# Two context transpositions at later places in the first attention's TensorE order, in other PSUM banks

### Which function is being tuned?

```python
B, Tx, D = x.shape            # 32, 100, 512
Txf = xf.shape[1]             # 722 context rows of 384 features
q = (x @ Wq + bq).reshape(B, Tx, 16, 32).transpose(0, 2, 1, 3)
k = (xf @ Wk + bk).reshape(B, Txf, 16, 32).transpose(0, 2, 1, 3)
v = (xf @ Wv + bv).reshape(B, Txf, 16, 32).transpose(0, 2, 1, 3)
scores = jnp.einsum('bhqd,bhkd->bhqk', q * SCALE, k)
probs = jax.nn.softmax(scores, axis=-1)
attn = jnp.einsum('bhqk,bhkd->bhqd', probs, v)
...
```

### What does the change do?

The transposition `fill(far, 1)` moves behind the second pair's scores, and `fill(far, 2)` behind the first turned head of that pair and the products of the last group of the batch before. In `PLAN`, `p1` goes to bank 3 and `q1` to bank 0 (from 1 and 3), and `f2` to bank 1 (from 0). ScalarE and VectorE do the copies in an order that matches. Nothing is computed otherwise.

```diff
-            ("p0", 0, 1), ("q0", 0, 0), ("f1", 2, 1), ("f2", 2, 0), ("p1", 0, 1), ("q1", 0, 3),
-            ("w3", -1, 2), ("k2", 1, 3), ("p2", 0, 1), ("q2", 0, 0), ("p3", 0, 1), ("q3", 0, 2),
+            ("p0", 0, 1), ("q0", 0, 0), ("f1", 2, 1), ("p1", 0, 3), ("q1", 0, 0), ("w3", -1, 2),
+            ("f2", 2, 1), ("k2", 1, 3), ("p2", 0, 1), ("q2", 0, 0), ("p3", 0, 1), ("q3", 0, 2),
...
                 fill(far, 0)
                 turn(b, 0)
+
+                score(b, 1)
                 fill(far, 1)
-
-                score(b, 1)
-                fill(far, 2)
                 turn(b, 1)
                 values(prev, 3)
+                fill(far, 2)
                 keys(nxt, 2)
...
                 fill_hi(far, 1)
-                fill_hi(far, 2)
                 turned(b, 1)
                 exp(b, 2)
+                fill_hi(far, 2)
+                exp(b, 3)
                 spread(prev, 3)
-                exp(b, 3)
                 key_hi(nxt, 2)
...
                 fill_lo(far, 0)
+                row_max(b, 2)
                 fill_lo(far, 1)
-                row_max(b, 2)
                 turned(b, 1)
                 row_max(b, 3)
                 fill_lo(far, 2)
```

### What does the profiler show before the change?

The page is one execution under the profiler, slowest core; times in us unless marked ns, Lnnn a source line. Parts: engine busy times, 40 slices in busy tenths (PEclk is TensorE's granted clock), DMA queues, the critical chain, the costliest instruction groups (busy, mean ns, idle before and its releaser), DMA issues.

```text
span 2857.8 us, 62681 instructions
## 1 busy us (share of the span) xinstructions
PE 2759.7 (97%) x24452; PEld 2381.4 (83%) x24452; DVE 1706.3 (60%) x3369; ACT 1595.8 (56%) x3438; POOL 258.0 (9%) x345
## 2 busy tenths in 40 slices
PE   8999999999999999999999988999999999799999
PEld 6978888888888888888888867989898989699998
DVE  4146666666666666666666665563636363666664
ACT  2346666666666666666666653433333433477775
POOL 0000000000000000000000000212222222222222
PEclk9999999999999999999999989999999999899999
DMA  6411111111111010101010123331312232655552
GB/s 216 159 51 47 29 46 29 45 31 37 38 28 48 26 50 26 50 26 50 26 50 26 34 60 91 90 91 52 88 53 78 64 73 72 164 156 157 159 159 63
DMA packets 220877, 202.72 MB, mean 71 GB/s; under 512 B 95697, under 2 KB 190289, under 8 KB 220626
## 3 DMA queue, kind: packets, MB, share of 16 engines
q1 hardware_dynamic: 220626, 199.13, 24.5%
HBM read 159.88 MB, written 39.21 MB: 70 GB/s over the span
## 4 chain that ended last, share of the span: by engine, by line
PE 91%; DVE 4%; issue 2%; ACT 1%; SPq 1%; DMA 1%; POOL 0%; POOLq 0%; DVEq 0%; ACTq 0%
PE a_ps L708 14%; PE a_ps L695 14%; PE a_ps L739 10%; PE t_ring L1318 10%; PE t_acc L1324 9%; PE a_ps L726 6%; PE a_ps L757 5%; PE b_sc L1890 4%; PE b_sc L1867 3%; PE a_ps L680 3%; PE t_ring L1299 2%; PE b_ff L1900 2%; PE b_tp L1855 2%; PE q_pq L424 2%; PE a_ps L760 1%
## 5 line engine op out<-in xcount | busy, mean ns | idle before, releaser
L988 DVE TENSOR_REDUCE a_nmax<-a_ps 100x1 f32<-100x722 f32 x512 | 459.8, 903 | 87.3 <-PE a_ps L726 82.5
L865 ACT ACTIVATE a_pr<-a_ps,a_nmax 100x722 f32<-100x722 f32 x512 | 440.4, 861 | 22.5 <-DVE a_nmax L988 17.4
L708 PE MATMUL a_ps<-wv_hl,a_cT 128*128 128x512 f32 (+1 forms) x1728 | 437.2, 400 | 0.0
L996 DVE COPY a_pT<-a_ps 128x300 f32<-128x300 f32 x512 | 239.5, 468 | 230.6 <-PE a_ps L739 227.4
L739 PE MATMUL a_ps<-ident,a_pr 100*128 100x100 f32 (+1 forms) x3072 | 362.0, 254 | 8.0 <-ACT a_pr L865 2.7
L708 PEld LDWEIGHTS a_ps<-wv_hl,a_cT 128*128 128x128 f32 (+1 forms) x1728 | 304.1, 182 | 71.5 <-issue 0.3
L739 PEld LDWEIGHTS a_ps<-ident,a_pr 100*128 100x128 f32 (+1 forms) x3072 | 290.8, 139 | 67.1 <-issue 55.0
L856 ACT ACTIVATE a_pT<-a_ps 128x300 f32<-128x300 f32 x512 | 216.0, 422 | 186.8 <-PE a_ps L739 184.7
L1318 PE MATMUL t_ring<-t_zT,t_w 128*128 128x320 f32 x1920 | 295.8, 309 | 0.1
L1318 PEld LDWEIGHTS t_ring<-t_zT,t_w 128*128 128x128 f32 x1920 | 289.1, 189 | 6.3 <-issue 0.5
L1324 PE MATMUL t_acc<-t_w,t_h_hl 128*128 128x512 f32 x1200 | 285.7, 390 | 0.0
(11 more groups left out here) (158 smaller groups left out, 3819.6 us busy)
## 6 DMA issues: line engine op xcount, KB each, us to landing
cn<-in_ctx_dram SPq DMA_DIRECT2D x48, 960.0 KB
t_w_raw<-in_L_xattn_W_dram SPq DMA_DIRECT2D x96, 256.0 KB, 2.8
b_cn<-in_ctx_dram SPq DMA_DIRECT2D x16, 960.0 KB
folded_queries<-t_wide SPq DMA_DIRECT2D x10, 960.0 KB, 5.2
b_tq<-folded_queries SPq DMA_DIRECT2D x64, 150.0 KB
xn<-in_x_dram SPq DMA_DIRECT2D x8, 800.0 KB
queries<-q_q SPq DMA_DIRECT2D x8, 800.0 KB, 4.5
a_qn<-queries SPq DMA_DIRECT2D x32, 200.0 KB, 5.5
```

The costliest lines, as they stand in the source:

```text
L708: last = nc.tensor.matmul(out[0:rows_of(t), :], cT[b.par][:, x, k, P * t:P * t + rows_of(t)], keep.wv_hl[:, y, k, :], start=(k, x, y) == ( ...
L865: nc.scalar.activation(pr[:, h % 4, :].rearrange("n (c m) -> n c m", c=2), scores(h % 2), ACT.Exp, bias=nmax[:, b.par, h:h + 1], accum_out ...
L988: nc.vector.tensor_reduce(nmax[:, b.par, h:h + 1], scores(h % 2), AX.XY, ALU.max, negate=True).then_inc(max_ready, 1)
L996: nc.vector.tensor_copy(pT[:, (h // 4) % 2, h % 4, 0:TB, :], turned_half(h, 0)[:, 0:AV].rearrange("p (t n) -> p t n", n=N)).then_inc(pT_re ...
```

### How long did it take before?

| what | value |
|---|---|
| time, median of 3 runs | 2860.74 us (2859.79 to 2861.39) |
| the profiled execution's own time | 2860.25 us |
| its span in the trace | 2857.8 us |
| TensorE busy | 2759.7 us (97%) |
| VectorE busy | 1706.3 us (60%) |
| ScalarE busy | 1595.8 us (56%) |
| share of TensorE in the chain that ended last | 91% |

### What did the forecast say?

The prediction took TensorE to bound the first attention. A gain of 0.47 us a batch, 15 us in 32 batches, with 2 us allowed for small waits, gave 2848 us, range 2841 to 2858 us.

### Did it help?

The kernel needs nearly the same time, 0.39% less.

The changed kernel takes 2850.19 us (median; 2847.69 to 2853.28) against 2861.91 us for the kernel before on the same chip (2859.79 to 2862.93). The ratio is 0.9961, with a 95% interval of 0.9949 to 0.9973: 11.7 us faster, clear of the scatter. The span of the profiled execution went from 2857.8 to 2848.3 us.

What follows compares the result with a forecast made beforehand.

Steps and rivals of the forecast that it cites:

- TensorE bounds the stage: First attention: TensorE is busy for 47.55 of one batch's 48.23 us, VectorE and ScalarE for about 32 us each.
- At most 0.68 us a batch to be won, its recorded idle time: First attention: only TensorE's idle time, at most 0.68 us in each of 32 batches, can be won, unless pipelining hides more.
- The new wait: Ahead of the second head: some 0.6 us until VectorE empties `f0` from bank 3; the head still starts 0.8 us earlier.
- The late `f2`: Behind the value products: `f2` is still owed there and costs its 0.33 us, leaving 0.47 us a batch.
- What pays: In front of `f1`: most of TensorE's idle time, a 0.56 us wait, into which the change puts 0.67 us of scores.
- 32 batches at 0.47 us less 2 us for small waits: First attention: 15 us gained in 32 batches, with 2 us allowed for small waits at the next head's bank and ScalarE's list.
- the strongest rival: Fourth head waits 0.7 us longer for its bank: each batch loses 0.2 us, time 2867 us; no chance of its own given.

### Why was the prediction right, and where a step of it missed?

**The main cause.** The gain comes from the bank of the second turned head of a batch (`turn(b, 1)`). In the kernel before, that head's first half landed in the bank of the transposition `f1` (`fill(far, 1)`; `f0` and `f2` are its neighbours) and could not start before ScalarE and VectorE had both been through `f1`: VectorE was through at 813.43 us, and the head started at 813.57. With only that head's two banks changed and every instruction in its old place, a batch takes 47.88 us instead of 48.23 us, and the kernel 2851.71 us instead of 2859.53 us. The rest of the 0.47 us that a batch gained, 0.12 us, comes from moving the scores ahead of `f1` (with the scores put back, a batch of the changed kernel takes 0.14 us more), and exists only with the new bank: with the scores moved alone a batch took 48.27 us, and the kernel 2862.21 us against 2859.53 us. In its section "Matmuls", the Trainium skill's "Perfetto Trace Analysis" advises that independent groups of products rotate through different banks, so that copying one out overlaps the next. The runs here agree, by 0.35 us a batch, and show more: the banks rotated in the kernel before too, and what counted was when the two engines that empty the former tenant had come to it in their lists. In each of the four kernels in which the second head is held up, it starts 0.14 or 0.15 us behind the end of VectorE's work on that tenant.

**TensorE bounds the stage: right.** What TensorE no longer waited came out of the period, which fell to 47.31 us and the kernel to 2835.51 us when the second head's first half was put into the bank of a key chunk, through which VectorE is 0.46 us earlier than through `f0`.

**At most 0.68 us a batch to be won, its recorded idle time: this step missed.** With the head in the key chunk's bank 0.92 us a batch were won (48.23 less 47.31). The prediction set its limit aside should pipelining hide more, and it did: the busy time of the same 533 products went from 47.55 to 47.30 us, so 0.25 us of waiting stood in rows that count as busy. The profile models the ends of products, so a wait behind one can fall inside its row: in the kernel before, the second head started 0.66 us behind `f2`, with only its banks changed 0.39 us, and `f2`'s row reads 0.55 us in both, although in the second case the head starts before that row's end. The Trainium skill's "Perfetto Trace Analysis", section "Identifying the Most-Contended Engine", calls the matmul row's busy share a poor measure of how near TensorE is to its limit, because pipelined products look smaller in the trace. The windows agree that the share misleads, though here the products' rows were too long, by the wait inside them: their busy time fell by 0.26 us a batch from the kernel before to the changed one, while that of the weight loads stood at 39.52 and 39.49 us.

**The new wait: right in place and nearly in size.** The prediction had the second head wait some 0.6 us for `f0`'s bank and start 2.25 us behind the first, 0.80 us earlier than before. It does wait there, 0.47 us by the record, and starts 2.30 us behind the first, 0.75 us earlier.

**The late `f2`: right.** It was to cost 0.33 us, as `f0` did, and costs 0.31 us: the keys start 0.39 us behind the product ahead of `f2`, and started 0.08 us behind it before. That makes 0.75 less 0.31, 0.44 us, which is also the mean gain over 29 periods; 0.47 us a batch was forecast.

**What pays: told in the wrong order.** The sum was right, but the prediction named the idle time in front of `f1` as the place where most was lost, and the scores as what the change puts there. The runs turn this round. The wait in front of `f1` can stay, and the bank alone gives three quarters of the gain; fill that wait and keep the bank, and nothing is gained (48.27 against 48.23 us a batch). Two waits in a row, on one chain of emptying, acted as one here: what was taken from the first came back at the second.

**32 batches at 0.47 us less 2 us for small waits: near in sum, by luck.** The 2 us were expected at the next head, the third, and the strongest rival had the fourth wait 0.7 us longer. In the traces the third head starts 1.59 us behind the keys ahead of it, and the fourth 0.72 us behind the scores ahead of it, in both kernels: nothing is lost there. From the first value group of the first attention to the last, the change gains about 15 us, as forecast, but otherwise made up: 12.8 us in 29 periods of 0.44 us and 2.3 us behind them, where the pipeline runs empty. Of this the profiled execution keeps 9.5 us (the medians 11.7 us), and what goes is lost outside the batches. The first value group comes 1.1 us later than before, so the last comes 14.1 us earlier; the second attention starts 12.8 us earlier, and 3.2 us more go in its first stretch. There, in the changed kernel's timeline, ScalarE stands still between the two halves of one copy:

```profile
2463.50 0.49 ACT L1932 ACTIVATE b_xT<-b_tp 128x384 fp32r<-128x384 f32 x1 [0.55 <-issue]
...
2466.98 0.45 ACT L1932 ACTIVATE b_xT<-b_tp 128x338 fp32r<-128x338 f32 x1 [3.00 <-remote]
...
2468.03 0.72 PE L1855 MATMUL b_tp<-ident,b_xk 128*128 128x128 f32 x3 [2.66 <-DVE b_xT L1991]
```

In the kernel before, the two halves ran together in 0.83 us. The change does not touch this stage. From its first scores to its first products with the values the stage took 17.7 us before, 20.9 us after, and 17.8 to 18.8 us in the four experiments, one of which, the one with the key chunk's bank, also shows such a stop, of 1.2 us. What held ScalarE is not settled; the profile names only a releaser that it does not know (`remote`). One profile of each kernel cannot tell whether the change has a part in it, nor why the first value group comes later.

### What carries over to other kernels?

Where products share a few banks, follow each bank back to its former tenant and ask when the slower of the engines that empty it comes to that tenant in its own list; then give the next product the bank that is through first. Before filling a wait with other work, look for the next wait on the same chain of emptying, since the filling may otherwise only move the idle time there, as it did here. Judge what is left by the mean period over many batches and by starts of instructions, not by recorded idle time alone.

### What did the runs show that was not expected?

The record of idle time on TensorE can rise while the period stands still. With the second pair's scores moved ahead of `f1` and nothing else changed, the view of waits from 400 to 1600 us reads as follows, against 14.1 us in 25 waits in the kernel before, with periods of 48.27 and 48.23 us:

```profile
PE a_ps L739 <- DVE a_cT L965: 23.4, 25, 0.9
```

Two short waits, in front of `f1` and of the second head, the second of them largely hidden in busy rows (47.55 us busy before, 47.33 us with the scores moved), had become one long one that shows.
